# Softmax normalisation of both columns as products with a scalar per row on GpSimd

### Which function is being tuned?

```python
def _conv1x1_relu(x, w, b):
    y = jnp.einsum('oc,bchw->bohw', w, x) + b[None, :, None, None]
    return jax.nn.relu(y)

xn = _gn(x)                      # (x - mean) / sqrt(var + eps) over 32 groups of channels
q = _conv1x1_relu(xn, wq, bq).transpose(0, 3, 2, 1)     # b w h c
k = _conv1x1_relu(xn, wk, bk).transpose(0, 3, 2, 1)
v = _conv1x1_relu(xn, wv, bv).transpose(0, 3, 2, 1)
attn = jnp.einsum('bwhc,bwgc->bwhg', q, k) / sqrt(C)
attn = jax.nn.softmax(attn, axis=-1)
out = jnp.einsum('bwhg,bwgc->bwhc', attn, v).transpose(0, 3, 2, 1)
return x + _conv1x1_relu(out, wfc, bfc)
```

### Which lines change?

The products that normalise the probabilities all stand on GpSimd. Before, column 0 was normalised on VectorE by two products with a scalar per row (one for each half of the rows), and column 1 on GpSimd by one product with a broadcast tensor. After, GpSimd has for each column a wait for the reciprocal, an increment of a semaphore that nobody waits for, and two products with a scalar per row, of 128 partitions by 256 columns each.

```diff
@@ GpSimd, step(i, par)
                 if live(i - 1):
-
-                    wait(pool, rsum_done[1], i)
-                    nc.gpsimd.tensor_tensor(
-                        probs[nxt][1][:, :, :], probs[nxt][1][:, :, :],
-                        rsum[1][:, :].rearrange("p (a o) -> p a o", o=1).to_broadcast([128, HALVES, H]),
-                        ALU.mult).then_inc(probs_done[1], 1)
+                    for w in range(PAIR):
+                        wait(pool, rsum_done[w], i)
+                        pool.sem_inc(norm_begun, 1)
+                        for a in range(HALVES):
+                            last = nc.gpsimd.tensor_scalar(probs[nxt][w][:, a, :], probs[nxt][w][:, a, :],
+                                                           rsum[w][:, a:a + 1], None, ALU.mult)
+                        last.then_inc(probs_done[w], 1)
@@ VectorE, step(...)
                 if live(i - 1):
                     wait(dve, exp_done[0], i)
                     nc.vector.reciprocal(rsum[0][:, :], sums[0][:, :]).then_inc(rsum_done[0], 1)
-                    wait(dve, rsum_done[0], i)
-                    for a in range(HALVES):
-                        last = nc.vector.tensor_scalar(probs[nxt][0][:, a, :], probs[nxt][0][:, a, :],
-                                                       rsum[0][:, a:a + 1], None, ALU.mult)
-                    last.then_inc(probs_done[0], 1)
```

More of the change, by code:

```diff
@@ L127, in build @@
         f_in_psum, y_done, res_done = sem("f_in_psum"), sem("y_done"), sem("res_done")
-        pieces_done = sem("pieces_done")
+        pieces_done, norm_begun = sem("pieces_done"), sem("norm_begun")
         stat_chain, var_done, rstd_done = sem("stat_chain"), sem("var_done"), sem("rstd_done")
```

### What does the profiler show before the change?

One profiled execution on the slowest core, in us unless ns is written; L12 is line 12 of the kernel. 1 busy time (PEld: TensorE's weight loads), 2 busy tenths in 40 slices (PEclk: granted clock), 3 DMA queues, 4 the chain that ended last, 5 costly groups with the idle time before them and its releaser, 6 DMA issues.

```text
span 3479.5 us, 75733 instructions
## 1 busy us (share of the span) xinstructions
PE 3400.3 (98%) x25094; PEld 2584.7 (74%) x25094; DVE 3259.7 (94%) x6904; ACT 3076.8 (88%) x7682; POOL 2286.0 (66%) x2070
## 2 busy tenths in 40 slices
PE   5999999999999999999999999999999999999996
PEld 3777777777777777777777777777777777777775
DVE  7999999999999999989999999999999999999885
ACT  4999999899998999989999899998999989999996
POOL 3666666666666666666666666666666666666664
PEclk9999999999999999999999999999999999999998
DMA  4004040040400404013040210403004040040202
GB/s 196 0 0 193 0 178 15 0 193 0 193 0 31 162 0 193 0 70 123 0 193 0 113 81 0 193 0 155 39 0 193 0 193 0 23 170 0 97 0 97
DMA packets 38090, 269.33 MB, mean 77 GB/s; under 512 B 4737, under 2 KB 5250, under 8 KB 5250
## 3 DMA queue, kind: packets, MB, share of 16 engines
q1 hardware_dynamic: 38018, 268.72, 19.5%
HBM read 134.48 MB, written 134.22 MB: 77 GB/s over the span
## 4 chain that ended last, share of the span: by engine, by line
PE 89%; DVE 7%; issue 1%; ACT 1%; POOL 0%; SPq 0%; DMA 0%; DVEq 0%; POOLq 0%; ACTq 0%
PE o_ps L203 24%; PE s_ps L203 19%; PE vf_ps L203 18%; PE t_ps L246 11%; PE q_ps L203 9%; PE k_ps L203 8%; DVE negmax_w L448 1%; DVE o_lo L452 1%; DVE x_sample L487 1%; DVE probsT_w L467 1%; DVE probs_w L429 1%; DVE pieces L373 1%; DVE v L437 0%; ACT q L305 0%; ACT k L308 0%
## 5 line engine op out<-in xcount | busy, mean ns | idle before, releaser
L340 POOL TENSOR_TENSOR probs_w<-probs_w,rsum_w 128x512 f32<-128x512 f32 x512 | 533.1, 1041 | 715.0 <-DVE rsum_w L443 715.0
L203 PE MATMUL o_ps<-probsT_w,v 128*128 128x256 f32 x4096 | 977.6, 381 | 0.5 <-ACT probsT_w L311 0.5
L284 ACT ACTIVATE probs_w<-s_ps,negmax_w 128x256 f32<-128x256 f32 x2048 | 947.6, 493 | 0.0
L203 PEld LDWEIGHTS o_ps<-probsT_w,v 128*128 128x128 f32 x4096 | 735.5, 189 | 206.2 <-ACT probsT_w L311 117.1
L350 POOL TENSOR_TENSOR k_lo<-k,k_hi 128x512 f16<-128x512 f32 x512 | 593.4, 1159 | 414.4 <-DVE k_hi L464 414.4
L448 DVE TENSOR_REDUCE negmax_w<-s_ps 128x2 f32<-128x512 f32 x1024 | 673.3, 679 | 4.0 <-PE s_ps L203 4.0
L305 ACT ACTIVATE q<-q_ps,bq_scaled 128x512 f32<-128x512 f32 x512 | 352.4, 688 | 322.1 <-PE q_ps L203 322.1
L346 POOL TENSOR_TENSOR x_lo<-xn,x_hi 128x512 f16<-128x512 f32 x512 | 596.7, 1166 | 1.6 <-ACT x_hi L296 1.6
L352 POOL TENSOR_TENSOR q_lo<-q,q_hi 128x512 f16<-128x512 f32 x512 | 597.4, 1167 | 0.0
L203 PE MATMUL s_ps<-k_hi,q_hi 128*128 128x256 f16 x2048 | 563.2, 275 | 6.0 <-POOL q_lo L352 5.9
L246 PEld LDWEIGHTS t_ps<-ident,probs_w 128*128 128x128 f32 x4096 | 478.8, 141 | 113.6 <-POOL probs_w L340 13.6
(11 more groups left out here) (67 smaller groups left out, 6856.2 us busy)
## 6 DMA issues: line engine op xcount, KB each, us to landing
x_sample<-in_x SPq DMA_DIRECT2D x128, 1024.0 KB, 7.3
out_x<-x_sample SPq DMA_DIRECT2D x128, 1024.0 KB, 9.4
w_raw<-in_L_conv_wq SPq DMA_DIRECT2D x1, 64.0 KB
w_raw<-in_L_conv_wk SPq DMA_DIRECT2D x1, 64.0 KB
w_raw<-in_L_conv_wv SPq DMA_DIRECT2D x1, 64.0 KB
w_raw<-in_L_conv_wfc SPq DMA_DIRECT2D x1, 64.0 KB
b_raw<-in_L_conv_bq SPq DMA_DIRECT2D x1, 0.5 KB
b_raw<-in_L_conv_bk SPq DMA_DIRECT2D x1, 0.5 KB
```

The costliest lines, as they stand in the source:

```text
L203: last = nc.tensor.matmul(psum, stationary, moving, start=(n == 0), stop=(n == len(pairs) - 1))
L284: last = nc.scalar.activation(probs[par][w][:, a, :], s_ps[w][:, a * H:(a + 1) * H], ACT.Exp, bias=negmax[w][:, a:a + 1], accum_out=sums[w ...
L340: nc.gpsimd.tensor_tensor(probs[nxt][1][:, :, :], probs[nxt][1][:, :, :], rsum[1][:, :].rearrange("p (a o) -> p a o", o=1).to_broadcast([1 ...
```

### How fast was the old version?

| | before |
|---|---|
| median of 3 executions | 3481.54 us (3479.78 to 3482.66) |
| the profiled execution: time, span | 3481.28 us, 3479.5 us |
| TensorE matmul busy | 3400.3 us, 98% of the span |
| VectorE busy | 3259.7 us, 94% |
| ScalarE busy | 3076.8 us, 88% |
| GpSimd busy | 2286.0 us, 66% |
| mean granted clock of TensorE | 0.996 of full speed |
| chain that ended last, by engine | TensorE 89%, VectorE 7%, ScalarE 1% |

### Did it help?

Run time went up by 12.2%.

The kernel after takes 3907.41 us (median of 4 executions, 3903.49 to 3909.56), against 3481.51 us before: a ratio of 1.122, 95% interval 1.120 to 1.124. It is 426 us slower.

A forecast was written before the change was run, and what follows sets the result against it. The prediction took TensorE to bound the kernel, with VectorE in the chain only once per sample. A gain of 0.85 us per sample, 13 us in all, gave 3481.5 - 13 = 3468.5 us, range 3461 to 3482 us.

The forecast's parts named there:

- TensorE bounds the kernel before: In an ordinary step TensorE is never idle: 6.59 us, all matmuls, which nothing changed on VectorE or GpSimd can shorten.
- taking the two products off VectorE wins about 13 us: The change takes 0.61 us per step off VectorE; gain put at 0.85 us per sample, 13 us in all.
- the few steps with the chained statistics: Once per sample VectorE adds chained statistics and the chain runs through it; about 1.0 us lost per sample, in 15 samples.
- a scalar product of 256 columns costs GpSimd 0.35 to 0.55 us: Each of GpSimd's four new products, estimated from half of the broadcast product's 1.04 us, reading one tensor and not two.
- the transposes and the next subtractions get their data in time up to 0.7 us per product: At 0.52 us each, GpSimd's four products end near 1802.9, before the transposes (1803.31) and k's subtraction (1805.05); holds to 0.7 us.
- The way to the other side: Scalar products cost GpSimd 0.9 us or more, its step becomes 7.0 us, kernel near 3700 us; slower by over 0.2%: 0.14.

### Why was the prediction wrong?

It forecast 3468.5 us, a gain of 13 us, and the kernel took 3907.4 us.

- **That TensorE bounds the kernel before, and that taking the two products off VectorE wins about 13 us: right in size, in part by luck.** With both columns on GpSimd in the broadcast form, the kernel took 3469.2 against 3483.5 us, 14 us less. But the prediction had all of it, 0.85 us per sample, come from the few steps with the chained statistics. In the sample that was read these became only 0.37 us shorter; another 0.35 us came from four steps in which VectorE only gathers statistics, and which the prediction took for ones that nothing can shorten. They had taken 6.67 to 6.68 us, and came down to 6.59 us.
- **That a scalar product of 256 columns costs GpSimd 0.35 to 0.55 us: this is the step that failed.** It took 925 ns as a median (964 ns as a mean), at best 914 ns. The estimate halved the broadcast product's 1.04 us for 512 columns and took some off because only one tensor is read. Neither inference holds. With one wide product per column of the image, a scalar product of 512 columns took 1.57 us; one of 256 took 0.92 us. Through these two points go 2.5 ns per column and 0.28 us per instruction, while the broadcast product has about 2.0 ns per column with everything in it. A constant in place of the tile's value saved only 0.07 us. Reading one tensor did not make the product cheaper than reading two; what in GpSimd makes it dear stays open.
- **That the transposes and the next subtractions get their data in time up to 0.7 us per product:** the actual duration was beyond this margin, so the forecast fell by its own rule. But the margin was also wrong in kind. It asked only when TensorE and the next GpSimd operation want their data, not what VectorE does at that moment. With column 1 alone in the scalar form and column 0 left on VectorE, GpSimd was busy for only 75% of the time, and the kernel still took 3819.5 us against 3483.5 us. The products end 0.8 us later, GpSimd's subtraction for x moves onto VectorE's copy of k to f16, and the copy takes 1157 ns as a median where it took 426 ns. With the copy written as a product by 1 that also writes out an accumulator, which the subtraction doesn't hold up, that kernel took 3624.4 us.
- **The way to the other side was named rightly and priced too low.** It supposed 0.9 us or more per product, 7.0 us of GpSimd's work in a step, and about 3700 us. The sum is right for 0.9 us (4.46 - 1.04 + 3.6 = 7.02 us). The four products took 3.79 us, 0.19 us more, and the subtraction for x, which the prediction left as it was, grew by 0.2 us. The step became 7.37 us. All ways to a slower kernel together had been given a chance of 0.14, which is little for an operation that no row had.

The main cause of the outcome: the scalar form of the product makes GpSimd the bound. Its products rise from 1.04 us to 3.79 us in an ordinary step, GpSimd is busy for 97% of the span, and TensorE waits for it ahead of the transposes. The same change with the broadcast form took 3469.2 us, so the form, with what it brings about, costs 438 us. A smaller part of these is the collision of GpSimd's subtraction for x with VectorE's copy of k: with the copy written so that it also writes out an accumulator, the subtraction fell from 1371 to 1160 ns as a mean and the kernel after took 3850.7 us, 57 us less.

The Trainium skill, page "GPSIMD Engine Reference", section "4.1 Engine selection", calls one-input operations on GpSimd roughly line-rate and two-input ones about twice as slow as VectorE. By that rule the scalar form would have been the cheaper one here; the traces say the contrary, 1.57 us against 1.04 us for 512 columns, and the measurement decides.

### What carries over to other kernels?

- When a change puts an operation on an engine in a form of which the trace has no row, its cost is the open term of the sum. Give the case in which it is dear a real chance, or measure the form by itself; do not take it from another form's duration by counting tensors.
- On GpSimd here, one product with a broadcast operand over 512 columns (1.04 us) beats two products with a scalar per row over 256 each (1.85 us). What was good in the change, unloading VectorE, is to be had with the broadcast form (3469.2 against 3483.5 us).
- An engine that is 66% busy has less room than that says. Before its work is lengthened or moved, look at what VectorE and GpSimd run side by side at the new place: products that ended 0.8 us later, on an engine that stayed a quarter idle, cost 336 us, and 195 us of these came back when one copy on VectorE no longer collided.

### What did the runs show of the hardware?

- GpSimd's product with a scalar per row: 922 ns for 128x256 f32, 1566 ns for 128x512. With a constant it takes 852 ns for 128x256. Its product with a broadcast tensor: 1041 ns for 128x512. VectorE's product with a scalar per row, 128x256: 350 ns.
- VectorE's f32 to f16 copy of 128x512 in SBUF takes 426 ns alone, and 1.17 us when it starts 0.6 us into a GpSimd subtraction; in both steps read it ended 0.28 us after that subtraction. In the other order, the subtraction (1166 ns) takes 1.38 to 1.49 us when it begins while VectorE's copy or normalisation of x runs.
- In these pairs the row that began second is the long one, but not always: a GpSimd product that had begun 0.27 us ahead of VectorE's normalisation took 1.08 us in place of 0.92 us, and the normalisation its usual 0.56 us.
- The scalar form of VectorE that also writes out an accumulator takes 686 ns for the same copy, between 668 and 700 ns over all 512, though nearly all of them ran beside the subtraction; reading the accumulator takes another 83 ns. It is the slower form by itself and made the kernel 195 us and 57 us faster in the two places where it was tried.
